# Reordering the first stage of a two-layer expert network: one load queue, an earlier neck, and products on zeros

## The diff under test

- All loads of the first stage go on one queue (SyncE's), in this order: tokens and weights of group 0, constants, those of group 1, small vectors and mask, those of groups 2 and 3, layer 0 weights, index tables. Before, ScalarE issued the constants and vectors, and GpSimd the mask and the index tables.
- The neck of group 0 is worked on ScalarE and VectorE ahead of the splits of group 1. The function table that the square root needs is loaded at the start, by a square root on `l0_max`.
- The router's bias comes as a product of a row of ones with a row of biases, accumulated in the router's sums, and no longer as an addition on VectorE.
- The choice is transposed as it is; 1 minus the choice is made by ScalarE when it copies the transpose out.
- The low parts of the normed tokens of groups 0 and 1, and of two quarters of the layer 0 weights, are made by VectorE in place of GpSimd.
- `prep_off(0)` comes after the first of the early dense products in place of after the router of group 1.
- 18 products of zeros into an unused bank are added, in sets of 7, 8 and 3.

```diff
@@ sync
                 for b in range(2 * g, 2 * g + 2):
                     load_profile(sp, b)
+                if g == 0:
+                    sp.dma_start(con[:, :], consts).then_inc(con_in, 16)
+                if g == 1:
+                    sp.dma_start(vec[:, :], vecs).then_inc(vec_in, 16)
+                    sp.dma_start(mask_raw, mask_w.rearrange("r (c n) -> r c n", c=DC)).then_inc(mask_in, 16)
...
             load_weights(w_l0, 0, True)
+            sp.dma_start(ic[:, :], iconsts).then_inc(types_in, 16)
+            sp.dma_start(type_sb[:, :], types).then_inc(types_in, 16)
@@ scalar
-            act.dma_start(con[:, :], consts).then_inc(con_in, 16)
-            act.dma_start(vec[:, :], vecs).then_inc(vec_in, 16)
...
-                act.activation(block_x[0:BLOCKS, cols(g)], prep_banks(g)[1][0:BLOCKS, :], ACT.Copy).then_inc(block_x_done, 1)
+                act.activation(block_x[0:BLOCKS, cols(g)], prep_banks(g)[1][0:BLOCKS, :], ACT.Identity, scale=-1.0, bias=1.0)\
+                   .then_inc(block_x_done, 1)
+            act.wait_ge(root_set, 1)
+            act.activation(l0_max, l0_max, ACT.Sqrt).then_inc(root_set, 1)
             x_high(0)
             cond_w_high(0)
+            neck(0)
             x_high(1)
             cond_w_high(1)
-            act.wait_ge(con_in, 16)
-            act.activation(ident_r[:, :], ident, ACT.Sqrt)
-            neck(0)
+            neck(1)
             x_high(2)
-            neck(1)
+            squares(0)
             cond_w_high(2)
-            squares(0)
+            deviation(0)
             split_hi(0, 0, 0)
-            deviation(0)
-            split_hi(0, 0, 1)
             squares(1)
             normed(0)
+            deviation(1)
             split_hi(0, 0, 2)
-            deviation(1)
-            split_hi(0, 0, 3)
+            split_hi(0, 0, 1)
             normed(1)
             blocks_off(0)
-            act.activation(ident_r[:, :], ident, ACT.Copy).then_inc(ident_done, 1)
+            split_hi(0, 0, 3)
@@ vector
-                link(dve.tensor_tensor(l0_logits, A[...], vec[:, V_RBIAS:V_RBIAS + BLOCKS]..., ALU.add))
-                link(dve.tensor_reduce(l0_max, l0_logits, AX_X, ALU.max))
+                logits = A[:, GT:GT + GT * BLOCKS].rearrange("p (t e) -> p t e", e=BLOCKS)
+                link(dve.tensor_reduce(l0_max, logits, AX_X, ALU.max))
...
-                link(dve.tensor_reduce(blocked, is_top, AX_X, ALU.add))
-                dve.tensor_scalar(blocked, blocked, -1.0, 1.0, ALU.mult, ALU.add).then_inc(blocked_done, 1)
+                dve.tensor_reduce(chosen, is_top, AX_X, ALU.add).then_inc(blocked_done, 1)
...
             x_low(0)
             cond_w_low(0)
+            neck_low(0)
             x_low(1)
             cond_w_low(1)
-            neck_low(0)
-            x_low(2)
             conditioned(0)
             neck_low(1)
             centred(0)
-            cond_w_low(2)
+            x_low(2)
             conditioned(1)
             inverse(0)
-            split_lo(0, 0, 0)
+            cond_w_low(2)
             centred(1)
             normed(0)
-            split_lo(0, 0, 1)
+            split_lo(0, 0, 0)
             inverse(1)
-            dve.wait_ge(vec_in, 16)
+            normed_low(0)
+            dve.wait_ge(root_set, 2)
             top_blocks(0)
             normed(1)
+            split_lo(0, 0, 2)
+            split_lo(0, 0, 1)
+            normed_low(1)
+            split_lo(0, 0, 3)
@@ gpsimd
-            pool.dma_start(mask_raw, mask_w.rearrange("r (c n) -> r c n", c=DC)).then_inc(mask_in, 16)
-            pool.dma_start(ic[:, :], iconsts).then_inc(types_in, 16)
-            pool.dma_start(type_sb[:, :], types).then_inc(types_in, 16)
...
-            normed_low(0)
-            split_set(0, 0)
-            for g in range(1, GROUPS):
+            for g in range(2, GROUPS):
                 normed_low(g)
@@ tensor
             def prep_router(g):
+                pe.matmul(A[:, GT:GT + GT * BLOCKS], ones_w[0:1, :], vec[0:1, V_RBIAS_ROW:V_RBIAS_ROW + GT * BLOCKS],
+                          start=True, stop=False, skip_group_check=True)
...
+            def keep_busy(n):
+                for i in range(n):
+                    pe.matmul(bank[3][:, :], spare[:, :], spare[:, :].unsqueeze(1).to_broadcast([P, GROUP // P, P]), start=True, stop=True)
+
+            pe.wait_ge(spare_set, 1)
+            pe.wait_ge(x_lo_done, 1)
+            keep_busy(7)
             prep_z(0)
+            keep_busy(8)
             prep_y(0)
             prep_z(1)
+            keep_busy(3)
             pe.wait_ge(con_in, 16)
...
             l0_up(0, 0)
+            prep_off(0)
             l0_up(0, 1)
             prep_router(1)
-            prep_off(0)
```

More of the change, by code:

```diff
@@ L60 @@
 V_ROUTER, V_RBIAS, V_B2, V_GW2, V_WR, V_GV = 0, 32, 48, 50, 58, 74
-V_COLS = V_GV + TYPES * EXPERTS1
+V_RBIAS_ROW = V_GV + TYPES * EXPERTS1
+V_COLS = V_RBIAS_ROW + GROUP // P * BLOCKS
 ROUTED = CHOICES * SUBS
@@ L93, in program @@
         ident_r = sb("ident_r", [P, P], F32R)
+        spare = sb("spare", [P, P], BF16)
         small = sb("small", [P, 530])
@@ L144, in program @@
         is_top = take(GT * BLOCKS * TOPK_BLOCKS).rearrange("p (t e k) -> p t e k", e=BLOCKS, k=TOPK_BLOCKS)
-        blocked, l0_logits = take(GT, BLOCKS), take(GT, BLOCKS)
+        chosen, l0_logits = take(GT, BLOCKS), take(GT, BLOCKS)
         l0_top, l0_index = take(GT, 8), take(GT, 8).bitcast(U32)
@@ L161, in program @@
         cond_w_hi_done, cond_w_lo_done = sem("cond_w_hi_done"), sem("cond_w_lo_done")
-        block_w_done, block_x_set = sem("block_w_done"), sem("block_x_set")
+        block_w_done, block_x_set, root_set, spare_set = sem("block_w_done"), sem("block_x_set"), sem("root_set"), sem("spare_set")
         z_ready, z_relu_done, z_hi_done, z_lo_done = sem("z_ready"), sem("z_relu_done"), sem("z_hi_done"), sem("z_lo_done")
@@ L447, in _ @@
                         blocks_off(1)
+                        act.activation(ident_r[:, :], ident, ACT.Copy).then_inc(ident_done, 1)
                     if t == 3:
@@ L605, in hidden @@
                                          h_hi[:, u % RING, :].bitcast(F32), ALU.max, ALU.subtract).then_inc(lo, 1)
-            nc.vector.memset(block_x[:, :], 1.0).then_inc(block_x_set, 1)
+            dve.memset(l0_max, 1.0).then_inc(root_set, 1)
+            dve.memset(spare[:, :], 0.0).then_inc(spare_set, 1)
+            dve.memset(block_x[:, :], 1.0).then_inc(block_x_set, 1)
             def x_low(g):
@@ L664, in top_blocks @@
                     dve.wait_ge(off_ready, g)
-                by_token = [P, GT, BLOCKS]
-                link(dve.tensor_tensor(l0_logits, A[:, GT:GT + GT * BLOCKS].rearrange("p (t e) -> p t e", e=BLOCKS),
-                                       vec[:, V_RBIAS:V_RBIAS + BLOCKS].unsqueeze(1).to_broadcast(by_token), ALU.add))
-                link(dve.tensor_reduce(l0_max, l0_logits, AX_X, ALU.max))
+                logits = A[:, GT:GT + GT * BLOCKS].rearrange("p (t e) -> p t e", e=BLOCKS)
+                link(dve.tensor_reduce(l0_max, logits, AX_X, ALU.max))
                 for i in range(GT):
-                    last = dve.tensor_scalar(l0_logits[:, i, :], l0_logits[:, i, :], l0_max[:, i:i + 1], EXP_UNDERFLOW,
+                    last = dve.tensor_scalar(l0_logits[:, i, :], logits[:, i, :], l0_max[:, i:i + 1], EXP_UNDERFLOW,
                                              ALU.subtract, ALU.max)
@@ L681, in top_blocks, with normed_low @@
                                        l0_index[:, :, 0:TOPK_BLOCKS].unsqueeze(2).to_broadcast(by_choice), ALU.is_equal))
-                link(dve.tensor_reduce(blocked, is_top, AX_X, ALU.add))
-                dve.tensor_scalar(blocked, blocked, -1.0, 1.0, ALU.mult, ALU.add).then_inc(blocked_done, 1)
+                dve.tensor_reduce(chosen, is_top, AX_X, ALU.add).then_inc(blocked_done, 1)
+            def normed_low(g):
+                dve.wait_ge(xn_hi_done, g + 1)
+                dve.tensor_tensor(act_lo[:, :, cols(g)], Y[:, :, cols(g)], act_hi[:, :, cols(g)].bitcast(F32),
+                                  ALU.subtract).then_inc(xn_lo_done, 1)
             x_low(0)
             cond_w_low(0)
+            neck_low(0)
             x_low(1)
             cond_w_low(1)
-            neck_low(0)
-            x_low(2)
             conditioned(0)
@@ L1192, in prep_router @@
                         last = pe.matmul(A[:, GT + i * BLOCKS:GT + (i + 1) * BLOCKS], Y[:, c, bass.ds(g * GROUP + i * P, P)],
-                                         vec[:, V_ROUTER + c * BLOCKS:V_ROUTER + (c + 1) * BLOCKS], start=(c == 0), stop=(c == DC - 1))
+                                         vec[:, V_ROUTER + c * BLOCKS:V_ROUTER + (c + 1) * BLOCKS], start=False, stop=(c == DC - 1),
+                                         skip_group_check=True)
                 last.then_inc(router_ready, 1)
@@ L1199, in prep_off @@
                 for i in range(GT):
```

(3 more changed lines are left out.)

## What the kernel has to compute

```python
# layer 0, conditioning: weights picked by profile id
z = relu(einsum('bsh,bhk->bsk', hidden, down_w[ids]) + down_b[ids])
y = hidden + einsum('bsk,bkh->bsh', z, up_w[ids]) + up_b[ids]
y = (y - mean(y)) * rsqrt(var(y) + 1e-5) * ln_g[ids] + ln_b[ids]
# layer 0, feed-forward
prob = softmax(y @ router_w.T + router_b)          # 16 blocks
mask = top 4 of prob, for each token
h = relu(where(mask, y @ w1 + b1, 0))              # 1024 wide, 64 per block
x = x + h @ w2 + b2
# layer 1: three shared and four chosen experts with a gate, then top 2 of 8 experts
...
```

## The kernel as it stood

| | |
|---|---|
| time, median of 3 runs | 993.91 us (992.61 to 994.34) |
| profiled execution, its own time | 997.61 us |
| its span | 995.8 us |
| TensorE busy | 917.4 us, 92% of the span |
| VectorE, ScalarE, GpSimd busy | 54%, 49%, 25% |
| mean granted clock of TensorE | 0.958 |

### One profiled run, no edit

One profiled execution on the slowest core, in us unless ns is written; L12 is line 12 of the kernel. 1 busy time (PEld: TensorE's weight loads), 2 busy tenths in 40 slices (PEclk: granted clock), 3 DMA queues, 4 the chain that ended last, 5 costly groups with the idle time before them and its releaser, 6 DMA issues.

```text
span 995.8 us, 16019 instructions
## 1 busy us (share of the span) xinstructions
PE 917.4 (92%) x6006; PEld 836.2 (84%) x6006; DVE 539.5 (54%) x933; ACT 489.5 (49%) x795; POOL 248.0 (25%) x142
## 2 busy tenths in 40 slices
PE   1869999899999999999999999991799999999995
PEld 1647877788888888889999999991699999999995
DVE  2654544532232225225467667654677777777772
ACT  3413332432243224224455555531688888888882
POOL 1430000303001000001113333323144444445543
PEclk9859999999999999999999999995699999999998
DMA  8210000697906002003455665514578898888872
GB/s 251 62 57 1 1 1 1 186 242 199 244 1 212 0 0 85 1 0 92 145 168 179 175 176 177 162 44 140 180 217 230 231 232 233 232 227 230 236 178 32
DMA packets 56836, 135.90 MB, mean 136 GB/s; under 512 B 10017, under 2 KB 27057, under 8 KB 56786
## 3 DMA queue, kind: packets, MB, share of 16 engines
q1 hardware_dynamic: 42242, 106.75, 36.0%
q0 software_dynamic: 13984, 27.86, 12.7%
q10 hardware_dynamic: 560, 0.60, 0.2%
HBM read 105.39 MB, written 29.79 MB: 136 GB/s over the span
## 4 chain that ended last, share of the span: by engine, by line
PE 85%; DVE 5%; DMA 5%; ACT 2%; issue 1%; POOL 1%; SPq 1%; POOLq 0%; ACTq 0%; DVEq 0%
PE bank L1127 26%; PE bank L1129 26%; PE bank L1128 26%; DMA big<-routed_x 1%; DMA big<-in_cond_w 1%; PE bank L1478 1%; PE bank L1192 1%; DMA out<-big 1%; PE bank L1244 1%; PE bank L1415 1%; PE bank L1166 1%; DMA routed_x<-rows,small 1%; PE bank L1324 1%; PE bank L1396 1%; DVE big L670 1%
## 5 line engine op out<-in xcount | busy, mean ns | idle before, releaser
L1127 PE MATMUL bank<-act_hi,w_hi 128*128 128x256 f32 (+2 forms) x912 | 296.4, 325 | 27.1 <-DVE act_lo L623 11.9
L1128 PE MATMUL bank<-act_lo,w_hi 128*128 128x256 f32 (+2 forms) x912 | 289.9, 318 | 0.0
L1129 PE MATMUL bank<-act_hi,w_lo 128*128 128x256 f32 (+2 forms) x912 | 289.9, 318 | 0.0
L604 DVE SCALAR_TENSOR_TENSOR h_lo<-bank,h_hi 128x512 fp32r<-128x512 f32 x192 | 132.5, 691 | 287.5 <-ACT h_hi L355 287.4
L355 ACT ACTIVATE h_hi<-bank 128x512 fp32r<-128x512 f32 x192 | 114.4, 598 | 333.7 <-PE bank L1129 266.0
L1127 PEld LDWEIGHTS bank<-act_hi,w_hi 128*128 128x128 f32 x912 | 178.2, 195 | 39.1 <-DVE act_lo L623 13.0
L1128 PEld LDWEIGHTS bank<-act_lo,w_hi 128*128 128x128 f32 x912 | 178.5, 196 | 10.2
L1129 PEld LDWEIGHTS bank<-act_hi,w_lo 128*128 128x128 f32 x912 | 178.2, 195 | 10.5
L1127 PE MATMUL bank<-h_hi,w_hi 128*128 128x512 f32 (+1 forms) x512 | 178.8, 349 | 2.7 <-DVE h_lo L604 2.7
L1129 PE MATMUL bank<-h_hi,w_lo 128*128 128x512 f32 (+1 forms) x512 | 172.6, 337 | 0.0
L1128 PE MATMUL bank<-h_lo,w_hi 128*128 128x512 f32 (+1 forms) x512 | 172.5, 337 | 0.0
(11 more groups left out here) (162 smaller groups left out, 961.6 us busy)
## 6 DMA issues: line engine op xcount, KB each, us to landing
raw<-in_w_moe SPq DMA_DIRECT2D x92, 512.0 KB, 4.7
raw<-in_w_ex SPq DMA_DIRECT2D x64, 512.0 KB, 4.1
routed_x<-rows POOLq DMA_DIRECT2D x2, 8385.0 KB, 43.4
raw<-in_w_sh SPq DMA_DIRECT2D x12, 512.0 KB, 4.3
big<-routed_x SPq DMA_DIRECT2D x22, 258.0 KB, 3.8
big<-in_moe_b SPq DMA_DIRECT2D x23, 128.0 KB, 5.2
big<-in_cond_w SPq DMA_DIRECT2D x8, 260.0 KB, 5.7
big<-in_xT SPq DMA_DIRECT2D x4, 512.0 KB, 14.8
```

The lines of the kernel that those rows point to most:

```text
L604: dve.scalar_tensor_tensor(h_lo[:, u % RING, :], bank[u % RING][:, :], 0.0, h_hi[:, u % RING, :].bitcast(F32), ALU.max, ALU.subtract).then ...
L1127: pe.matmul(out, a_hi, b_hi, start=start, stop=False, skip_group_check=True)
L1128: pe.matmul(out, a_hi, b_lo, start=False, stop=False, skip_group_check=True)
L1129: return pe.matmul(out, a_lo, b_hi, start=False, stop=stop, skip_group_check=True)
```

## On the chip

Change in run time: -0.43%.

| | before | after |
|---|---|---|
| median, 20 runs each | 993.81 us (987.84 to 999.18) | 988.99 us (986.57 to 990.63) |
| ratio, 95% interval | | 0.9957 (0.9944 to 0.997) |
| profiled execution, its own time | 997.61 us | 988.02 us |
| its span | 995.8 us | 986.2 us |

The kernel became 4.8 us faster by the medians; 979 us had been forecast.

The account below looks back on a forecast made before the run. A serial chain through loads, ScalarE, VectorE and short products, not TensorE, was taken to set the dense part's begin. Gains of 9, 4, 3 and 1.5 us less 2 to 3 made about 15: 993.9 - 15 = 979 us, range 971 to 987.

Parts of the forecast that it names:

- That an earlier end of the first stage reaches the end of the kernel: After the dense part of layer 0 begins, TensorE works nearly without a break, so an earlier begin should reach the end whole.
- First term: Neck of group 0, at 23.48 us behind group 1's splits: moving it ahead brings it to about 14.5 us, gaining 9 us.
- the software queue's small packets: Front of the kernel: 1,486 packets, 23.8% of DMA time from 5 to 10 us, leave; group 1's weights should no longer hold the neck.
- The way to the other side: Mask ahead of group 2's tokens: if they land after 38 us, the chain slips about 5 us, to 999 us; slower 0.04.
- Second term: Four small operations of L670, 4.71 us in group 0, 0.66 in group 1: GpSimd's splits go to VectorE, returning 4 us.
- Third term: Averaging products, 3.80 us at half clock: zeros may keep the clock up there and in products around it, 3 us.
- The small terms: Bias product and earlier transpose give perhaps 1.5 us; VectorE's four more splits and GpSimd's colliding mask work cost 2 to 3.

## Looking back

### Why the prediction was wrong

The main cause of the small gain is the load of the block mask. With 97 rows it runs on one DMA engine: from 13 to 19.5 us of the changed kernel only 26 GB/s moved, at a busy share of 0.07 of the 16 engines, and the issue of group 2's tokens behind it took 9.68 us. (With the mask cut in the kernel before, all 16 engines moved 347 GB/s from 5 to 15 us, 22 each.) ScalarE has to split those tokens before it squares group 0, so the square waited until 32.0 us. With the load cut into 96 rows and 1 row at the same place of the queue, the issue took 0.59 us and the kernel 981.6 us in place of 989.0, 2.6 us above the forecast of 979. The Trainium skill has the rule in "DMA: Bandwidth & Descriptors", section "Why a DMA increments its semaphore by 16 and not by 1": a load runs on the largest number of engines, up to 16, that divides the count of the slowest dimension of both its sides, which makes one engine of 97 rows and 16 of 96. These runs agree, with a busy share of one engine for the 97 rows, and 9.68 us of issue behind them against 0.59 when they were cut.

**That an earlier end of the first stage reaches the end of the kernel: right, to within 2.5 us.** In eight profiled executions the time from the end of that stage to the end of the kernel was 922 to 924.5 us.

**First term, 9 us for moving the neck (the first products) of group 0 ahead: the neck moved, the chain did not.** It was forecast to start at about 14.5 us and started at 12.63 in place of 23.48. But the square of group 0 came only 2.5 us earlier (34.51 to 32.00 us), and the end of group 0's router products 1.9 us earlier (50.0 to 48.1). The step that failed is the one that put the lateness of group 1's weights, which had held the neck, down to the software queue's small packets, and so counted nothing in the sum for the mask. With the mask put back on the software queue and the small packets still out of it, the weights of group 1 landed at 22.5 us: the mask's one engine had made them late. In the kernel before, cutting the mask's load alone brought them from 20.8 to 13.4 us and the time from 993.8 to 986.1 us, with the small packets where they were. The change took the obstacle out of the way of group 1's weights and set it ahead of group 2's tokens.

**The way to the other side was the right mechanism, thought too unlikely.** The prediction named the mask ahead of group 2's tokens as a danger, with a landing after 38 us and 999 us. The tokens landed at 31.0 us, which left part of the gain; as the likely case, priced at that landing, it would have cut the first term from 9 us to about 2.

**Second term, 4 us for the four small VectorE operations in group 0's choice of blocks: right in size, wrong in reason.** They took 0.66 us in place of 4.69. The prediction gave this to the splits that moved from GpSimd to VectorE. With those splits back on GpSimd they still took 0.66 us, across a running split, and the kernel 988.4 us: it is the bias product that lets them read the sums from PSUM, out of GpSimd's way. So the size came true by another part of the change than the one it was counted for. The Trainium skill, "SBUF — State Buffer", section "SBUF: two separate sides", says that VectorE and GpSimd share one pair of SBUF ports, and that a VectorE operation with two SBUF inputs and a GpSimd operation that reads SBUF hold it against each other for a whole instruction. The trace agrees, with 4.69 us where the operations read both inputs from SBUF and 0.66 where they read the sums from PSUM.

**Third term, 3 us for a higher TensorE clock by the products of zeros: missed.** The averaging products of group 1 took 3.64 us against 3.80. TensorE stood idle from 23.2 to 33.1 us while the tokens were missing, the granted clock was 0.50 behind that, and the variance products of group 0 took 3.57 us where they had taken 1.95. Nor do the zeros help when the hole is closed: with the mask cut, the averaging products took 1.84 us both with the zeros and without, and the kernel 981.6 us with them and 981.2 without.

**The small terms.** The 2 to 3 us counted against the change for VectorE's added splits and GpSimd's work on the mask were not found in the changed kernel: with the splits back on GpSimd the kernel took 988.4 us against 989.0, within the scatter, and GpSimd's work on the mask is not on the chain. With the mask cut it was, and lengthened two VectorE splits by 2.5 us together. The 1.5 us for the bias product and the earlier transpose were not measured apart.

**The starting point.** The rows that the forecast was built on came from an execution of 997.6 us, 3.8 us above the median of its kernel. Between the two profiled executions the first stage got 9.1 us shorter; between the medians the time fell by 4.8.

What the rest of the change is worth can be read twice. With the mask whole in both kernels it is 993.8 - 989.0 = 4.8 us, and with the mask cut in both it is 986.1 - 981.6 = 4.5 us, though in both pairs the mask also changes its queue. In the traces of the second pair the four small operations give 2.3 us of it (2.94 to 0.66 us). How the remainder is shared by the neck's order and the earlier transpose was not tried apart. Why the kernel before scatters over 11 us and the changed one over 4 is open too.

### What to carry to other kernels

Look at the row count of every load. Here one of 97 rows ran on a single DMA engine and delayed what queued behind it, on its own queue and, from the software queue, on another; cut into 96 rows and 1 row it did neither. In the profile it showed as a stretch of some microseconds at 26 GB/s and as an issue of many microseconds. Find such a load before reordering work around the transfers that seem late. And before a forecast is built on rows, see how far their execution lies from the median.

### What the runs showed of the hardware

- The load on one engine holds the next issuing instruction of its queue: 9.68 us for the tokens behind the mask, 12.26 us for the index table when the mask stood last. With the mask on the software queue SyncE's issues were held all the same: two of them took 5.75 us together, where the pairs before took 1.4 to 1.5:

```profile
12.68 5.75 SPq L266 DMA_DIRECT2D big<-in_cond_w  x2
```

- The same small VectorE operations beside GpSimd's splits: 4.69 us for four when they read SBUF, 0.66 us when they read PSUM.
- The column of the granted clock can mislead at the start: without the zeros it reads 1.00 from 8 to 14 us, while the products go 0.21 us apart, which is 256 columns at 1.2 GHz; from 24.6 us on, at the same reading, they go 0.12 us apart. The stretches view of the kernel with the mask cut and no zeros:

```profile
8.00:14.00 6.00, 2.90 (x12) 2.63 (x12) 1.23 (x1) 1.51 (x4) 0.00 (x0) 1.00 1.00 264
```
